# Padded keys of a full attention made by ScalarE from PSUM instead of by GpSimd from SBUF

### What is the reference?

```python
def _L1_attn_ref(x, Wq, bq, Wk, bk, Wv, bv, Wo, bo):
    ...
    q = _rope(proj(Wq, bq))
    k = _rope(proj(Wk, bk))
    v = proj(Wv, bv)
    scores = jnp.einsum('bhqd,bhkd->bhqk', q, k) / jnp.sqrt(jnp.asarray(HEAD_DIM, dtype=x.dtype))
    attn = jax.nn.softmax(scores, axis=-1)
    ctx = jnp.einsum('bhqk,bhkd->bhqd', attn, v)
    ctx = ctx.transpose(0, 2, 1, 3).reshape(B, T, D_MODEL)
    return ctx @ Wo + bo
```

### What was edited?

ScalarE writes `padded` straight from PSUM, with two activations for each key chunk (multiplied by a column that is one in the even or the odd strips, plus a column that is one in their HI and LO rows). GpSimd's products, the tile `ks` and the semaphore between them are left out. The spread units stand in steps 9 to 12 of a phase instead of 7 to 10.

```diff
--- before.py
+++ after.py
@@ -911,7 +911,7 @@
     hi, lo = sb("a1_hi", [P, 2, S], F32R), sb("a1_lo", [P, 2, S], F32R)
     spread_hi, spread_lo = sb("a1_spread_hi", [P, 2, G, P], F32R), sb("a1_spread_lo", [P, 2, G, P], F32R)
     qs, qm = (sb("a1_" + n, [P, 2, S], F32R) for n in ("qs", "qm"))
-    ks, padded = sb("a1_ks", [P, 2, S], F32R), sb("a1_padded", [P, G, 2, S], F32R)
+    padded = sb("a1_padded", [P, G, 2, S], F32R)
     vaug = sb("a1_vaug", [P, TB, NH, SH])
     halfmax, negmax = sb("a1_halfmax", [P, 2, QT, GH, NQC]), sb("a1_negmax", [P, QT, GH])
     placed = sb("a1_placed", [P, QT, P])
@@ -924,12 +924,12 @@
     rolled_ready, high_ready, split_ready = (sem("a1_rolled_ready"), sem("a1_high_ready"),
                                                        sem("a1_split_ready"))
     v_zeroed, spread_ready = sem("a1_v_zeroed"), sem("a1_spread_ready")
-    max_joined, padded_ready = sem("a1_max_joined"), sem("a1_padded_ready")
+    max_joined = sem("a1_max_joined")
     weighted, summed_kept, recip_ready = sem("a1_weighted"), sem("a1_summed_kept"), sem("a1_recip_ready")
     max_high, placed_ready = sem("a1_max_high"), sem("a1_placed_ready")
     SUMS = ps[:, 7, :]
     NMAX, AHEAD = QT * NQC * 2, 4
-    SPREAD_AT = 7
+    SPREAD_AT = 9
 
     HEADS = (0, 2, 1, 3)
 
@@ -1089,17 +1089,6 @@
                 pool.wait_ge(high_ready, ONE + count + 1)
                 nc.gpsimd.tensor_tensor(lo[:, kind, at], rope[:, c, 0, :], hi[:, kind, at].bitcast(F32), ALU.subtract).then_inc(split_ready, 1)
 
-            def pad(line, b, k):
-
-                for c in range(NQC):
-                    line.wait_done(pool, ("spread", k, 1, c))
-                    alone(pool)
-                    for odd in range(2):
-                        ins = nc.gpsimd.tensor_scalar(padded[:, k % G, odd, c * CH:(c + 1) * CH],
-                                                      ks[:, k % 2, c * CH:(c + 1) * CH].bitcast(F32), strip[:, 2 + odd:3 + odd], None,
-                                                      ALU.mult)
-                    ins.then_inc(padded_ready, 1)
-
             def begin(ring, line):
                 take_all(ring, first_units())
                 take_all(line, first_line())
@@ -1107,8 +1096,6 @@
                 for kind in range(2):
                     for c in range(NQC):
                         split(ring, line, 0, 0, kind, c)
-                pad(line, 0, 0)
-                pad(line, 0, 1)
                 scatter.step(pool, 0)
 
             def phase(ring, line, b, k, last=False):
@@ -1120,8 +1107,6 @@
                     for kind in range(2):
                         for c in range(NQC):
                             split(ring, line, b, 1, kind, c)
-                if not (last and k + 2 >= G):
-                    pad(line, b, k + 2)
                 if k == G:
                     scatter.step(pool, b + 1)
 
@@ -1152,7 +1137,7 @@
 
                 t, c, pair = max_of(n)
                 if n == 0:
-                    pe.wait_ge(padded_ready, ONE + (b * G + k + 1) * NQC)
+                    line.wait_done(pe, ("spread", k, 1, NQC - 1))
                 for j in range(2):
                     rows = half_rows(2 * j + pair)
                     ins = nc.tensor.matmul(banks[:, j, :], qs[rows, k % 2, t * P:(t + 1) * P],
@@ -1329,7 +1314,13 @@
             def keep_strips(ring, b, bank, k, kind, c):
 
                 at = slice(c * CH, (c + 1) * CH)
-                return nc.scalar.activation((ks if kind else qs)[:, k % 2, at], bank, ACT.Identity, bias=strip[:, kind:kind + 1])
+                if kind:
+                    for odd in range(2):
+                        ins = nc.scalar.activation(padded[:, k % G, odd, at], bank, ACT.Identity, bias=strip[:, 1 + odd:2 + odd],
+                                                   scale=strip[:, 3 + odd:4 + odd])
+                else:
+                    ins = nc.scalar.activation(qs[:, k % 2, at], bank, ACT.Identity, bias=strip[:, 0:1])
+                return ins
 
             def keep_values(ring, b, bank, ahead, c):
                 return nc.scalar.copy(vaug[:, 4 * c:4 * c + 4, :, 0:HD1], bank.rearrange("p (t h d) -> p t h d", h=NH, d=HD1))
@@ -1343,8 +1334,6 @@
                 for n, unit in take_all(line, units):
                     if unit[0] == "spread" and unit[1] >= 2 and unit[2:] == (0, 0):
                         ring.wait_done(act, ("turn", unit[1] - 2))
-                    if unit[0] == "spread" and unit[1] >= 2 and unit[2:] == (1, 0):
-                        act.wait_ge(padded_ready, ONE + (b * G + unit[1] - 1) * NQC)
                     if unit == ("values", 1, 0):
                         act.wait_ge(weighted, ONE + (b + 1) * G * NSTEP)
                     line.wait_full(act, n)
@@ -1391,7 +1380,7 @@
     "cos0": (P, S), "sin0": (P, S), "mask": (P, 2 * W),
     "gate0": (P, E, F), "up0": (P, E, F), "down0": (P, E * FB, D),
     "router1": (D, E), "bo1": (P, D), "qkv1": (P, 5, D), "wo1": (P, D), "bias1": (P, 5),
-    "cos1": (P, S), "sin1": (P, S), "spread": (P, 2, G, P), "strip": (P, 4),
+    "cos1": (P, S), "sin1": (P, S), "spread": (P, 2, G, P), "strip": (P, 5),
     "up1": (P, E, F), "bup1": (P, E * FB), "down1": (P, E * FB, D), "bdown1": (1, E, D),
 }
 
@@ -1541,7 +1530,7 @@
     r = np.arange(P) % rows
     one = ((r == HI) | (r == LO)).astype(f)
     odd = [(np.arange(P) // rows % 2 == i).astype(f) for i in range(2)]
-    d["strip"] = np.stack([np.zeros(P, f), one, odd[0], odd[1]], 1)
+    d["strip"] = np.stack([np.zeros(P, f), one * odd[0], one * odd[1], odd[0], odd[1]], 1)
     d["up1"] = c(a["L1_ffn_w1"].transpose(1, 0, 2))
     d["bup1"] = c(a["L1_ffn_b1"].reshape(E * FB, P).T)
     d["down1"] = c(a["L1_ffn_w2"].reshape(E * FB, P, D).transpose(1, 0, 2))
```

### What did one profiled run look like?

How to read it: one execution, slowest core, us unless ns; L and a number is a source line. 1 busy time by engine, 2 the same in 40 slices (tenths; PEclk the granted TensorE clock), 3 DMA queues, 4 the chain that set the end, 5 groups by cost and what they waited for, 6 DMA issues and landing times. The chain is left out here.

```text
span 2395.5 us, 44799 instructions
## 1 busy us (share of the span) xinstructions
PE 2016.1 (84%) x12912; PEld 1194.1 (50%) x12913; DVE 1527.0 (64%) x3338; ACT 1301.6 (54%) x3095; POOL 679.1 (28%) x688
## 2 busy tenths in 40 slices
PE   4599989999999979999223899999999999995991
PEld 4367667676767756666222333443343334332770
DVE  5587777787878752222353987877777787860331
ACT  1256556565565645565111276777676677774440
POOL 0333344443444321111456113121312311200115
PEclk9999999999999989999656699999999999998995
DMA  8000000000000011111210000000000000001112
GB/s 271 27 17 17 17 26 24 17 17 17 26 23 17 17 44 37 39 38 39 72 41 1 9 1 1 1 8 4 1 1 11 1 1 2 10 1 74 44 44 75
DMA packets 53803, 67.99 MB, mean 28 GB/s; under 512 B 9313, under 2 KB 42977, under 8 KB 52962
## 3 DMA queue, kind: packets, MB, share of 16 engines
q1 hardware_dynamic: 43618, 45.03, 5.9%
q0 software_dynamic: 9984, 20.47, 2.8%
HBM read 41.34 MB, written 24.12 MB: 27 GB/s over the span
## 5 line engine op out<-in xcount | busy, mean ns | idle before, releaser
L1377 ACT ACTIVATE a_probT<-ps 128x512 f32<-128x512 f32 x1024 | 544.8, 600 | 256.8 <-PE ps L1211 255.7
L1271 DVE TENSOR_REDUCE a_halfmax<-ps 128x2 f32<-128x1024 f32 x512 | 601.6, 1221 | 119.7 <-PE ps L1158 115.9
L1211 PE MATMUL ps<-a_qm,a_padded 64*128 64x512 f32 x1024 | 363.0, 446 | 9.4 <-ACT a_probT L1377 7.2
L536 ACT ACTIVATE a_prob<-a_masked,a_negmax 128x256 f32<-128x256 f32 (+1 forms) x512 | 249.2, 488 | 207.8 <-DVE a_negmax L467 206.5
L1158 PE MATMUL ps<-a_padded,a_qs 64*128 64x512 f32 x1024 | 285.7, 477 | 45.7 <-DVE a_halfmax L1271 23.6
L1211 PEld LDWEIGHTS ps<-a_qm,a_padded 64*128 64x128 f32 x1024 | 161.4, 187 | 304.9 <-ACT a_probT L1377 273.0
L357 PE MATMUL ps<-a_xnb,a_w_qk 128*128 128x512 f32 x512 | 256.1, 625 | 36.6 <-DMA a_w_qk<-in_qkv 19.6
L1221 PE MATMUL ps<-a_probT,a_vaug 128*32 128x512 f32 x2048 | 275.3, 610 | 0.7 <-ACT a_probT L1377 0.7
L316 POOL TENSOR_TENSOR a_qk<-a_rope 128x512 f32<-128x512 f32 x128 | 163.2, 1287 | 337.2 <-DVE a_rope L450 336.2
L1098 POOL TENSOR_SCALAR a_padded<-a_ks,strip 128x512 fp32r<-128x512 f32 x64 | 99.3, 1563 | 495.3 <-ACT a_ks L1332 495.3
L809 POOL DMA_DIRECT2D rows_out<-e_y x120 | 64.7, 539 | 489.3 <-DVE e_y L894 450.5
(11 more groups left out here) (187 smaller groups left out, 3298.8 us busy)
## 6 DMA issues: line engine op xcount, KB each, us to landing
a_w_qk<-in_qkv SPq DMA_DIRECT2D x16, 512.0 KB, 3.5
e_xt<-rows_in SPq DMA_DIRECT2D x120, 64.0 KB, 1.7
rows_out<-e_y POOLq DMA_DIRECT2D x120, 64.0 KB, 1.8
rows_in<-n_zeros SPq DMA_DIRECT2D x1, 4864.0 KB, 29.2
up<-in_up SPq DMA_DIRECT2D x2, 2048.0 KB, 14.6
down<-in_down SPq DMA_DIRECT2D x2, 2048.0 KB, 7.5
rows_in<-n_zeros SPq DMA_DIRECT2D x1, 2816.0 KB, 38.8
x<-in_x SPq DMA_DIRECT2D x8, 256.0 KB, 5.5
```

Source lines behind the costliest of these rows:

```text
L536: nc.scalar.activation(prob[:, m % 2, h, keys(m)], masked[:, m % 2, h, keys(m)], ACT.Exp, bias=negmax[:, m % 2, h:h + 1], scale=-1.0, accu ...
L1211: nc.tensor.matmul(line_bank(n), padded[rows, k % G, HEADS[i] % 2, kt * P:(kt + 1) * P], qm[rows, k % 2, qc * CH:(qc + 1) * CH], start=Tru ...
L1271: nc.vector.tensor_reduce(halfmax[:, k % 2, t, pair::2, c], banks, AX.X, ALU.max, negate=True).then_inc(dve_free, 1)
L1377: nc.scalar.activation(probT[:, u % NPB, :], line_bank(n), ACT.Exp, scale=HD1 ** -0.5).then_inc(line_free, 1)
```

### What were the times without the change?

| | before |
|---|---|
| time, median of 3 (lowest, highest) | 2397.24 us (2394.98, 2398.89) |
| the profiled execution: time, span | 2397.24 us, 2395.5 us |
| TensorE matmul busy | 2016.1 us, 84% |
| VectorE busy | 1527.0 us, 64% |
| ScalarE busy | 1301.6 us, 54% |
| GpSimd busy | 679.1 us, 28% |
| GpSimd making `a_padded` (L1098) | 64 instructions, 99.3 us, mean 1563 ns |
| ScalarE copying keys out (L1332, `a_ks`) | 32 instructions, 22.0 us, mean 689 ns |

### What happened to the run time?

The kernel now needs 0.59% more time.

| | before | after |
|---|---|---|
| median (lowest, highest) | 2396.49 us (2394.98, 2398.89), 4 runs | 2411.66 us (2407.93, 2413.29), 4 runs |
| span of the profiled execution | 2395.5 us | 2411.9 us |
| ScalarE busy | 1301.6 us | 1323.5 us |
| GpSimd busy | 679.1 us | 579.1 us |

The ratio of the times is 1.0059, 95% interval 1.0047 to 1.0072: slower by about 15 us.

What follows compares the result with a forecast made beforehand. The prediction took full attention to be bound by TensorE, 48.45 of 50 us busy. Its terms, 17 us for second activations, 1 for the copy of the sums, minus 2 at the start, gave +16 us: 2413 us, range 2403 to 2420.

Steps and rivals of the forecast that it cites:

- The slack of ScalarE can't be used where the new work lands.: Loop, ring of three PSUM banks: a later release by ScalarE moves TensorE itself, despite ScalarE's 11 us in 50 to spare.
- About 0.6 us for each chunk, 17 us in all.: 28 key chunks in the loop: each second activation, adding 0.57 us, costs about 0.6 us; 17 us.
- The copy of the sums in a step without a spread costs 0.1 us in each phase.: Step 8, now without a spread: the copy costs an estimated 0.1 us in each of 14 phases, 1 us in all.
- The first score of the stage no longer waits 2.2 us for GpSimd.: Ahead of the loop: the first score no longer waits 2.2 us for GpSimd's product, giving 2 us back.
- The later place leaves two steps between the last key chunk and the first scores that read it.: Spreads moved from steps 7 to 10 to steps 9 to 12: two steps left before the first scores, called enough.
- Beyond the copy of the sums the move of the spreads was given no price.: Spreads moved to steps 9 to 12: only the copy of the sums in step 8 was priced, 1 us.
- The forecast of 16 us: Whole kernel: 17 + 1 - 2 = +16 us, to 2413 us; chance of slower 0.83.
- The rival, that TensorE catches up on the late bank: Steps with a spread: TensorE catches up within the next step; 2394 us. No separate chance; faster 0.07, within 0.2% 0.1.

### Why was the prediction right?

The main cause: the second activation of a key chunk keeps one of three PSUM banks for another 0.76 us, and TensorE, which is busy nearly all the time in this stage and issues in order, stands still for it, 28 times in the loop. That is not argued only. With three activations for each key chunk, of which only the first read PSUM and held the bank, the kernel took 2397.32 us, the time before within 0.1% (ratio 1.0004); with two that both hold it, it took 2411.66 us, and 2415.73 us with the spreads in the same steps 7 to 10; with a third one that held it too, 2444.94 us; with the third one behind the release, 2416.57 us. The three kernels with three activations keep ScalarE busy for 1342.0, 1344.4 and 1342.6 us, nearly the same, and take 2397, 2445 and 2417 us: what orders the times is how long the bank is held. GpSimd's products are left out in all of them, so taking them off GpSimd is not what costs.

- *The slack of ScalarE can't be used where the new work lands.* Right. ScalarE had 11 us of 50 to spare, but TensorE's third score in the step writes the bank that the key chunk has to free, and the weighing follows it in order. TensorE waited 17.9 us in 28 places that did not exist before.
- *About 0.6 us for each chunk, 17 us in all.* The mechanism was right, the size was low. The step with a key chunk went from 3.36 to 4.12 us, 0.76 us more, which makes 28 x 0.76 = 21.3 us. All 28 of these steps last 4.11 to 4.13 us after the change, and 3.35 to 3.42 us in the kernel that moves the spreads alone, where the key chunks stand in the same steps with one activation. The 0.57 us for the second activation was read from two activations without a scale column (1.26 us for the pair); those with a scale column take 775 ns on the mean instead of 689 and 1.45 us for the pair.
- The Trainium skill ("ScalarE: Activation LUTs", What ACT_TABLE_LOAD costs) states that each per-partition operand adds about 93 ns to an activation and that activations in a row overlap by about 93 ns. The rows agree: 775 - 689 = 86 ns for the scale column, and 2 x 0.775 - 1.45 = 0.10 us of overlap.
- *The copy of the sums in a step without a spread costs 0.1 us in each phase.* Right as far as the rows show: 2.70 us (1429.43 to 1432.13) against 2.61 without the copy, 1.3 us over 14 phases.
- *The first score of the stage no longer waits 2.2 us for GpSimd.* Right in kind. From TensorE's first product of the stage to the first score the time went from 25.2 us (1286.7 to 1311.9) to 23.7 us (1288.8 to 1312.5), 1.5 us less. The stage itself starts 2.1 us later in the profile. That arose ahead of it, where the change does nothing and the mean granted clock up to 1260 us was 0.92 instead of 0.94. With the loop's 15.4 us this makes 2.1 - 1.5 + 15.4 = 16.0 of the 16.4 us by which the profiled executions differ; the medians differ by 15.2.
- *The later place leaves two steps between the last key chunk and the first scores that read it.* It leaves one, step 13, as those scores open step 14. One was enough for ScalarE: its pair of activations ends at 1447.00 us and the scores start at 1448.48. It was not enough for GpSimd, as the last paragraph of this section shows.
- *Beyond the copy of the sums the move of the spreads was given no price.* A term was missing. In the kernel before, TensorE waited about 0.4 us in each phase for VectorE to place the maxima before it turned them, 7.8 us in all. With the double activations in two of the last steps before that point, 2.0 us are left. With the spreads put back in steps 7 to 10 and all else as changed, the wait was 7.0 us, and the excess over the kernel before 18.0 us instead of 15.2. With the spreads late and a single activation, the maxima were in place 2.47 us behind the last weighing, against 1.58 us in the changed kernel and 2.24 before. So it takes both: the halt of TensorE for the second activation, late in the phase, is what lets VectorE catch up.
- The sum with measured terms is 21.3 + 1.3 - 1.5 - 5.8 = 15.3 us, against 15.2 measured. The match is better than the terms are: within the loop they make 16.8 us and the traces show 15.4, and what makes up the 1.4 us is open. The forecast of 16 us was so close partly by luck, because two errors of 4 to 6 us, a held bank priced too low and a gain not seen, had opposite signs.
- The rival, that TensorE catches up on the late bank, is out: all 28 steps with a key chunk are lengthened, and the loop with them, from 788.0 to 803.4 us.

Why the spreads had to stay early before: moved alone, with GpSimd still padding, the kernel took 2426.7 us, since GpSimd's pair of products (3.10 us) came too late for the first scores and TensorE waited 21.5 us for it. The ScalarE path is what makes the late place possible, and its halt of TensorE is what makes it pay; it costs more than the late place returns.

### What carries over to other kernels?

Price added work by what it holds, not by whose engine has slack: an instruction between a producer's last write and the release of a shared PSUM bank costs the producer all that it adds to the hold if the producer is the bound (0.76 us each here), and the same instruction behind the release costs little: 2 to 4 us for 28 of them here. If a result has to be written twice from PSUM, copy it once, release the bank, and make the other forms from SBUF in gaps of the same engine. And when work is moved in a schedule, read the waits of the bounding engine at the new neighbours as well: they can shrink.

### What was not expected of the hardware?

A wait of TensorE can cost more than its length. With waits of 0.65 us in each step with a key chunk the mean granted clock of the loop stayed at 0.99, as in the kernel before. In the kernel with a third activation that held the bank these waits were up to 1.31 us, and behind one of them the clock went from 1.00 to 0.50 (1.2 GHz) and the following weighing took 1.93 us instead of 1.06; the mean clock of the loop was 0.95. But the same wait came without a fall too: between 1500 and 1600 us that kernel had four of 1.30 or 1.31 us at a granted clock of 1.00. Of the 32 us that the third activation added, its duration explains about 19 (28 x 0.67), and 8 of the 28 steps, those that reach into stretches at the lower clock, last longer than that explains. What else has to come together for it to fall is not shown here.

With the move alone, the waits for GpSimd were 19 us more than before, the waits for the placed maxima 6 us less, and the kernel lost 29; its mean clock in the loop was 0.97. How much of the 15 us or so that are left is the clock was not measured by itself.
